# Order of the opening loads and the lift's product, the batch norm's aggregation, and the place of the low rows in the projection

### Which function is being tuned?

```python
h = concat([x, gx, gy], -1)                  # x: (32, 64, 64, 1)
v = (h @ p_w + p_b).transpose(0, 3, 1, 2)    # the lift, to 32 channels
for i in range(4):
    x1 = irfft2(kept_modes(rfft2(v)) * W[i]) # 24 x 12 modes, 32 x 32 mixing each
    x2 = einsum('bcxy,cd->bdxy', v, w_w[i]) + w_b[i]
    v = x1 + x2
    mean, var = v.mean((0, 2, 3)), v.var((0, 2, 3))
    v = (v - mean) * rsqrt(var + 1e-5) * bn_g[i] + bn_b[i]
    if i < 3: v = relu(v)
h = squeeze(einsum('bcxy,cu->bxyu', v, q_w) + q_b)
h = h + attention(layernorm(h))
h = h + mixture_of_experts(layernorm(h))
```

### What was edited?

Four weight blocks are loaded ahead of the constants, where two were. The lift's product (`liftt` with `params`) goes behind the first four mixing groups, in another bank (`PA[0]`), and TensorE then waits until VectorE has copied it. GpSimd's zeroing of `slots_x` waits for the first mixing group. The norm aggregates 48 records during the last pair of images (`three_quarters`) and 16 at the end, joins them as mean and mean square, and has TensorE average both in one product. The products of the low rows stand ahead of image 6 of the projection, where they stood behind image 7.

```diff
--- before.py
+++ after.py
@@ -345,7 +345,7 @@
                             if p == 0:
                                 sp.dma_start(dst[r + 4:r + 7], gv[c]).then_inc(pix_in[s], 16)
 
-            for i in range(2):
+            for i in range(4):
                 load_weights(0, i)
             for q in range(QG):
                 r = slice(q * CH, (q + 1) * CH)
@@ -358,8 +358,6 @@
             for dst, src in ((fxs, c_fxs), (fyw, c_fyw), (txs, c_txs), (tyx, c_tyx), (avg, c_avg)):
                 sp.dma_start(dst[:, :], src).then_inc(consts_in, 16)
             sp.dma_start(qb[:, :], q_b.rearrange("(a c) -> a c", a=1).broadcast_to([128, 1])).then_inc(consts_in, 16)
-            for i in range(2, 4):
-                load_weights(0, i)
 
             late_weights(0)
             for p in range(JN // 2):
@@ -468,7 +466,7 @@
             nz = SLOT_TILES * 64 // 2
             pool.memset(big[:, 0, 0:nz], 0.0).then_inc(zeroed, 1)
             pool.wait_ge(zeroed, 5)
-            pool.wait_ge(d_full, 1)
+            pool.wait_ge(w_used, 1)
             for h in range(2):
                 pool.dma_start(slots_x[h * SLOT_TILES * 64:(h + 1) * SLOT_TILES * 64, :].rearrange("(p r) n -> p (r n)", p=128),
                                big[:, 0, 0:nz]).then_inc(slots_zeroed, 16)
@@ -757,24 +755,35 @@
                         take(p, c, 1)
                         if c in (2, 5) and p < JN // 2 - 1:
                             turn(p + 1, c // 3)
+                        if p == JN // 2 - 1 and c == 2:
+                            three_quarters(l)
+
+            def three_quarters(l):
+                dve.wait_ge(stat_done, l * JN * NC + 48)
+                dve.bn_aggr(bn[:, 10:12], stats[:, 0:48, :]).then_inc(bn_chain, 1)
+                dve.wait_ge(bn_chain, l * 9 + 1)
+                dve.scalar_tensor_tensor(bn[:, 11:12], bn[:, 10:11], bn[:, 10:11], bn[:, 11:12], ALU.mult, ALU.add).then_inc(bn_chain, 1)
+                dve.wait_ge(bn_chain, l * 9 + 2)
+                dve.tensor_scalar(bn[:, 10:12], bn[:, 10:12], 0.75, None, ALU.mult).then_inc(bn_chain, 1)
 
             def norm(l):
-                n = [0]
+                n = [3]
 
                 def step(ins):
                     n[0] += 1
                     ins.then_inc(bn_chain, 1)
-                    dve.wait_ge(bn_chain, l * 5 + n[0])
+                    dve.wait_ge(bn_chain, l * 9 + n[0])
                 dve.wait_ge(stat_done, (l + 1) * JN * NC)
                 dve.sem_inc(dve_past, 1)
 
-                dve.bn_aggr(bn[:, 0:2], stats[:, :, :]).then_inc(bn_mm, 1)
-                dve.wait_ge(bn_mm, l * 4 + 2)
-                step(dve.tensor_tensor(bn[:, 3:4], bn[:, 0:1], PD[0][:, 0:1], ALU.subtract))
-                dve.scalar_tensor_tensor(bn[:, 3:4], bn[:, 3:4], bn[:, 3:4], bn[:, 1:2], ALU.mult, ALU.add).then_inc(bn_mm, 1)
+                step(dve.bn_aggr(bn[:, 0:2], stats[:, 48:64, :]))
+                step(dve.scalar_tensor_tensor(bn[:, 1:2], bn[:, 0:1], bn[:, 0:1], bn[:, 1:2], ALU.mult, ALU.add))
+                dve.scalar_tensor_tensor(bn[:, 0:2], bn[:, 0:2], 0.25, bn[:, 10:12], ALU.mult, ALU.add).then_inc(bn_mm, 1)
+                dve.wait_ge(bn_mm, l * 4 + 4)
                 step(dve.tensor_scalar(bn[:, 2:3], PD[0][:, 0:1], -1.0, None, ALU.mult))
-                dve.wait_ge(bn_mm, l * 4 + 4)
-                dve.tensor_scalar(bn[:, 4:5], PD[1][:, 1:2], EPS, None, ALU.add).then_inc(bn_sq, 1)
+                dve.scalar_tensor_tensor(bn[:, 3:4], bn[:, 2:3], bn[:, 2:3], PD[0][:, 1:2], ALU.mult, ALU.subtract).then_inc(dve_past, 1)
+                dve.wait_ge(dve_past, 2 * l + 2)
+                dve.tensor_scalar(bn[:, 4:5], bn[:, 3:4], -1.0, EPS, ALU.mult, ALU.add).then_inc(bn_sq, 1)
                 dve.wait_ge(bn_sq, 2 * l + 2)
                 step(dve.reciprocal(bn[:, 6:7], bn[:, 5:6]))
                 step(dve.tensor_tensor(bn[:, 8:9], bn[:, 6:7], cur[:, 129:130], ALU.mult))
@@ -805,7 +814,7 @@
                 g = gsum[:, k * KX:(k + 1) * KX].rearrange("p (h x) -> p h x", h=2).unsqueeze(3).to_broadcast([128, 2, 12, B])
                 dve.tensor_tensor(spec[:, k, 0:KX, :].rearrange("p (h x) b -> p h x b", h=2), src, g, ALU.add).then_inc(free, 1)
             dve.wait_ge(d_full, 2)
-            dve.tensor_copy(lmix, PD[1][:, 0:128]).then_inc(d_free, 1)
+            dve.tensor_copy(lmix, PA[0][:, 0:128]).then_inc(d_free, 1)
             dve.wait_ge(d_free, 4)
             dve.sem_inc(lmix_ready, 1)
             mixing(0)
@@ -824,7 +833,7 @@
                     dve.wait_ge(col_zero, 1)
                 forward(l)
 
-            chain = [5 * (LAYERS - 1)]
+            chain = [9 * (LAYERS - 1)]
 
             def then(ins):
                 chain[0] += 1
@@ -1166,11 +1175,6 @@
                                    stop=True)
                 mm.then_inc(full, 1)
 
-            pe.wait_ge(consts_in, NCONST)
-            for g in range(4):
-                mm = pe.matmul(PD[1][g * 32:(g + 1) * 32, 0:128], liftt[:, :], params[:, 0, 0:128], start=True, stop=True)
-            mm.then_inc(d_full, 1)
-
             def forward(l):
                 fa, fb, fc, fd = A0 + l * AL, B0 + l * BL, C0 + l * CL + CI, D0 + l * CL + CI
                 single = l == LAYERS - 2
@@ -1230,7 +1234,7 @@
                 pe.wait_ge(a_free, A0 + l * AL + 2)
                 pe.wait_ge(b_free, B0 + l * BL + 2)
                 pe.wait_ge(c_free, C0 + l * CL + 2)
-                pe.wait_ge(d_free, D0 + l * CL + 2)
+                pe.wait_ge(d_free, D0 + l * CL + (2 if l > 0 else 1))
                 for i in range(4):
                     pe.wait_ge(w_ready, l * STEPS + i + 1)
                     w = wslot[i].rearrange("p (x k n) -> p x k n", x=6, k=4)
@@ -1242,6 +1246,12 @@
                                 last = pe.matmul(banks[k * 32:(k + 1) * 32, o:o + 64], spec[r, k, kx, :], w[r, x_, k, :],
                                                  start=True, stop=True)
                     last.then_inc((w_used, w_used, pe_past, m_full)[i], 1)
+                if l == 0:
+                    pe.wait_ge(consts_in, NCONST)
+                    for g in range(QG):
+                        last = pe.matmul(PA[0][g * 32:(g + 1) * 32, 0:128], liftt[:, :], params[:, 0, 0:128], start=True, stop=True)
+                    last.then_inc(d_full, 1)
+                    pe.wait_ge(lmix_ready, 1)
                 for t in range(3):
                     if t > 0:
 
@@ -1329,9 +1339,7 @@
 
             def norm(l):
                 pe.wait_ge(bn_mm, l * 4 + 1)
-                pe.matmul(PD[0][:, 0:1], avg[:, :], bn[:, 0:1], start=True, stop=True).then_inc(bn_mm, 1)
-                pe.wait_ge(bn_mm, l * 4 + 3)
-                pe.matmul(PD[1][:, 1:2], avg[:, :], bn[:, 3:4], start=True, stop=True).then_inc(bn_mm, 1)
+                pe.matmul(PD[0][:, 0:2], avg[:, :], bn[:, 0:2], start=True, stop=True).then_inc(bn_mm, 3)
 
             mixing(0)
             inverse(0, True)
@@ -1406,6 +1414,11 @@
             pe.matmul(PD[0][:, 402:403], shift, qcol[:, 0:1], start=True, stop=True).then_inc(q_prep, 1)
 
             for j in range(JN):
+                if j == 6:
+                    turned_part(2)
+                    turned_part(3).then_inc(p1_full, 1)
+                    turned_part(4)
+                    turned_part(5).then_inc(p1_full, 1)
                 for c in range(NC):
                     if c % 4 == 0:
                         pe.wait_ge(b_free, j * 2 + b0 + c // 4 + 1)
@@ -1414,11 +1427,6 @@
                     pe.matmul(PB[c // 4][r:r + 32, :], qscaled[:, :], big[:, j, c * CW:(c + 1) * CW], start=True,
                               stop=True).then_inc(v_free, 1)
 
-
-            turned_part(2)
-            turned_part(3).then_inc(p1_full, 1)
-            turned_part(4)
-            turned_part(5).then_inc(p1_full, 1)
 
             pe.wait_ge(p1_ready, 2)
             for j in range(JN):
```

### What did one profiled run look like?

The page is one execution under the profiler, slowest core; times in us unless marked ns, Lnnn a source line. Parts: engine busy times, 40 slices in busy tenths (PEclk is TensorE's granted clock), DMA queues, the critical chain, the costliest instruction groups (busy, mean ns, idle before and its releaser), DMA issues.

```text
span 893.3 us, 24039 instructions
## 1 busy us (share of the span) xinstructions
PE 654.1 (73%) x10804; PEld 391.7 (44%) x10804; DVE 577.3 (65%) x761; ACT 317.7 (36%) x464; POOL 99.8 (11%) x136
## 2 busy tenths in 40 slices
PE   6469994667569993676579987997987998049900
PEld 4446662112345551111545545653824886037600
DVE  4247886897458876896478867994724668406511
ACT  1104555940115556910025558800441322006400
POOL 2000000000000000000000000000001000756675
PEclk9568997787789996787889998998988987569955
DMA  7400001000320000001300000003013300247612
GB/s 247 160 12 8 9 7 71 1 1 5 141 72 2 2 3 0 2 1 72 116 30 2 2 2 3 3 3 142 13 30 99 131 2 1 62 110 147 110 26 44
DMA packets 52345, 42.30 MB, mean 47 GB/s; under 512 B 40295, under 2 KB 46356, under 8 KB 51476
## 3 DMA queue, kind: packets, MB, share of 16 engines
q1 hardware_dynamic: 44788, 32.89, 12.3%
q0 software_dynamic: 3872, 6.82, 3.0%
q10 hardware_dynamic: 3584, 1.06, 0.5%
HBM read 32.36 MB, written 8.39 MB: 46 GB/s over the span
## 4 chain that ended last, share of the span: by engine, by line
PE 64%; DVE 17%; POOL 7%; issue 7%; SPq 3%; DMA 1%; ACT 1%; POOLq 0%; DVEq 0%
PE banks L1308 12%; PE banks L1289 7%; PE banks L1201 7%; PE banks L1216 6%; DVE pool L694 5%; PE banks L1298 4%; PE banks L1277 4%; DVE pool L683 4%; POOL slots_x L493 3%; POOL big L510 3%; PE banks L1185 3%; PE banks L1449 3%; PE banks L1369 2%; DVE pool L744 2%; PE banks L1414 2%
## 5 line engine op out<-in xcount | busy, mean ns | idle before, releaser
L538 ACT ACTIVATE big<-banks,cur 128x512 f32<-128x512 f32 x192 | 121.4, 683 | 175.6 <-PE banks L1308 175.6
L750 DVE BATCH_NORM_STATS2 pool<-big 128x6 f32<-128x512 f32 x192 | 120.7, 679 | 63.7 <-ACT big L538 63.7
L1308 PEld LDWEIGHTS banks<-tyx,pool 64*128 64x128 f32 x1536 | 98.3, 196 | 85.4 <-issue 78.6
L683 DVE STREAM_TRANSPOSE pool<-big 128x1024 f32<-128x1024 f32 x96 | 112.1, 1230 | 14.7 <-PE banks L1201 10.0
L1308 PE MATMUL banks<-tyx,pool 64*128 64x128 f32 x1536 | 117.3, 295 | 5.1 <-DVE pool L744 5.1
L1201 PE MATMUL banks<-pool,fyw 32*32 32x512 f32 x1536 | 74.4, 799 | 57.9 <-DVE pool L694 43.5
L524 ACT ACTIVATE big<-big,bn 128x1024 f32<-128x1024 f32 x96 | 109.0, 1230 | 2.2 <-DVEq L782 2.2
L744 DVE STREAM_TRANSPOSE pool<-banks 128x2048 f32<-128x2048 f32 x24 | 88.6, 3706 | 4.1 <-PE banks L1277 4.1
L483 POOL MEMSET big<- 1x2048 f32 (+3 forms) x6 | 4.3, 712 | 664.7 <-DMA pixels_out<-big 664.4
L1216 PE MATMUL banks<-pool,fxs 64*64 64x384 f32 x384 | 68.0, 832 | 9.2 <-DVEq L698 5.1
L1289 PE MATMUL banks<-big,cur 64*64 64x512 f32 x512 | 71.6, 630 | 2.6 <-DVE pool L744 2.6
(11 more groups left out here) (235 smaller groups left out, 748.9 us busy)
## 6 DMA issues: line engine op xcount, KB each, us to landing
pool<-in_L_tok_fw SPq DMA_DIRECT2D x24, 768.0 KB, 5.2
pool<-in_w_first SPq DMA_DIRECT2D x4, 1024.0 KB, 8.8
slots_x<-big POOLq DMA_DIRECT2D x2, 1536.0 KB, 7.7
pool<-slots_x SPq DMA_DIRECT2D x24, 128.0 KB, 2.6
slots_y<-big SPq DMA_DIRECT2D x48, 32.0 KB, 2.4
slots_y<-big POOLq DMA_DIRECT2D x48, 32.0 KB, 2.4
pool<-in_x SPq DMA_DIRECT2D x64, 8.0 KB
pool<-in_w_two ACTq DMA_DIRECT2D x16, 32.5 KB
```

What stands on the lines that cost most here:

```text
L538: act.activation(dst, P[c % 2].rearrange("p (h n) -> p h n", h=2), ACT.Identity, bias=cur[:, 128:129]).then_inc(free, 1)
L683: dve.transpose(vt[:, (2 * j + i // 2) % 3, o:o + 1024], big[:, j, i * 1024:(i + 1) * 1024]).then_inc(vt_ready, 1)
L750: dve.bn_stats(stats[:, (2 * p + a) * NC + c, :], src).then_inc(stat_done, 1)
L1308: last = pe.matmul(o, zt[m, p % 2, c * 4 + k, :], tyx[m, :], start=False, stop=(k == 3))
```

### How fast was the old version?

| what | value |
|---|---|
| profiled execution, time | 895.09 us |
| its span | 893.3 us |
| granted TensorE clock, mean of the span | 0.832 |
| PE, DVE, ACT, POOL busy | 73%, 65%, 36%, 11% |
| chain that ended last, by engine | PE 64%, DVE 17%, POOL 7%, issue 7%, SP's queue 3% |
| load of `fw`, a block of 768 KB, issue to landing | 5.2 us (median of 24) |
| zeroing of `slots_x`, 2 transfers of 1536 KB | 7.7 us (median) |

### What was predicted before the run?

The path was taken to run through SyncE's queue in the opening, the norm three times, and the projection's end: 3.5 + 4.4 + 2.4 = 10.3 us off 890.3, about 880.0, stated as 880.5, range 874 to 886.5.

### Faster or slower?

Change in run time: -0.59%.

The changed kernel takes 886.5 us (median of 22 runs, 882.58 to 891.99), the kernel before, timed beside it, 891.8 us (22 runs, 885.1 to 896.49). The ratio is 0.9941, with a 95% interval of 0.9923 to 0.9959: 5.3 us less (3.7 to 6.9), where 10.3 were forecast.

The account below looks back on a forecast made before the run.

Parts of the forecast that it names:

- the norm: Alone on the chain three times: shorter last aggregation and one matrix product fewer save 1.45 us each, 4.4 us in all.
- the opening: Start of the kernel: mixing no longer waits for the constants' last transfer, freeing up to 5.3 us; gain put at 3.5.
- the end of mixing: In the opening: hangs on the sixth weight block, asked for earlier but sharing the DMA engines with 3 MB of zeroing.
- the 1.27 that the forecast had kept on the path: In the opening: the lift product's own 1.27 us, which stays on the path when moved behind the first four mixing groups.
- the early one of 48: In the norm: early aggregation, about 2 us, falls where VectorE waits for ScalarE, and five more column steps absorb it.
- the forecast's 1.45: Saving per norm: aggregation about 0.6 us, one 0.60 us product gone with its hand-over, one small VectorE step added.
- The low rows: Projection's end: products moved to the seventh image leave transposes and copies 3.9 us to hide behind; 2.4 us go.
- The slower side: Zeroing delays blocks five and six beyond their gain, idle TensorE gets the low clock longer: 894 us; chance of slower 0.02.

### Why the forecast had the direction right and the size wrong

**What was measured.** The kernel got 5.3 us faster (ratio 0.9941, 0.9923 to 0.9959), not 10.3. The main cause of the gain is the norm: its three stretches, from the last aggregation's start to the first normed value, fell from 14.59 to 9.84 us, 4.75 less. The main cause of the shortfall is the opening, forecast at 3.5 us and worth 0.1 in the trace: the change alone in the opening measured 1.0018 of the kernel before (0.9994 to 1.0043). So the gain stayed within 1% (0.6%), which the forecast had held for less likely (0.40) than one over 1% (0.58).

**The opening: the step that failed.** The forecast had the end of mixing hang on the sixth weight block, and took 3.5 us as left over after that block and the fifth had shared the DMA engines with 3 MB of zeroing. Both halves of the step were wrong. Mixing did start 6.1 us earlier (23.31 for 29.40). But block six is not on the path, before or after: TensorE first reads it 2.6 to 3.1 us after its negation has ended (an estimate from the spacing of its products). It came 0.77 us earlier though asked for about 7 us earlier, and that cost nothing. What the end of mixing hangs on is TensorE's work and its stops, with every operand there. These were 2.46, 1.40 and 1.42 us and became 1.16, 6.33 and 2.17, 4.4 us more in all, while the DMA engines were busy all of the time (share 1.00 from 28 to 36 us). The lift's product, now inside mixing, took 1.1 us with its copy, near the 1.27 that the forecast had kept on the path. The forecast had no term for the stops.

With the zeroing held back until block six was in and nothing else altered, the stops were 1.42 and 1.66 us, the third was gone, and the first lift started at 52.53 us in place of 57.94. So the zeroing is shown to be what took the gain of this stretch. The whole kernel came to 0.9899 of the one before (0.9865 to 0.9932), which overlaps the changed kernel's interval. With the zeroing at its old place and the rest of the change kept, the long stop was gone as well (1.39 us) and the first lift came at 54.91. There mixing started 1.1 us later, and the last constant was issued at 29.30 us, not 21.85, with blocks five and six behind it, so that TensorE waited 0.9 us for block five.

The Trainium skill, page "DMA: Bandwidth & Descriptors", section "Issuing engines are not separate DMA queues", says that transfers started by different engines run on the same 16 DMA engines and interleave. The trace agrees: 402 GB/s from 28 to 36 us with GpSimd's and SyncE's transfers together, and the landing of the zeroing 11.6 us where it was 7.7.

The stops stand 128 matmul instructions with their 128 weight loads apart. The traces tie them to TensorE's own instructions: in the kernel before, the changed one and three variants of its opening, each of the 14 stops in mixing ended 1.3 to 1.9 us after a 16 KB packet of the instruction queue had landed. In the changed kernel the packet that ends the stop of 6.33 us started at 32.87 us, 6.0 us after TensorE had gone on, where the kernel before had 1.1 and 1.3 us; the packet itself took 0.94 us, no longer than before. That it stood behind the zeroing's packets in the meantime is the reading that fits; no row names what it waited for. The Trainium skill, page "Runtime: NRT & Kernel Launch", section "Instruction fetch mechanics", has instructions refilled by DMA in blocks of 16 KiB, 256 instructions, at a cost that is mostly hidden. The trace agrees with the block: packets of 16 KB, 128 + 128 instructions. The cost was not hidden here, and the measurement decides: 6.33 us with the DMA engines full, and 1.2 to 2.5 at the other stops of the two kernels.

**The norm: right in place and size.** The forecast had one aggregation of 16 records and one matrix product left on the chain, for 4.4 us in three norms; measured 4.75 in the traces. The aggregation of 16 records took 0.60 us, as estimated, and the early one of 48 (1.44 us) was hidden: the last record ended 2.04 us behind TensorE's last product with it and without it. Two small VectorE steps came in and not one; at 0.17 to 0.23 us each they fit into the 0.45 us that the forecast's 1.45 had left below the 1.30 of the aggregation and the 0.60 of the product, so that margin was luck. By itself the new norm measured 0.9972 (0.9947 to 0.9997).

**The low rows: the mechanism right, the size off.** The forecast was that two transposes and two copies vanish behind the last two images of the projection and give 2.4 us; measured 1.80. They did vanish from the path. But of the four groups of products that were moved, only 0.91 us had stood on it; the rest ran beneath the first transpose. Ahead of the last images they cost 1.73 us, all on the path, since TensorE sets the pace of the projection; the projection's products behind them took 0.2 us less. The term left out is 1.73 less 0.91 less 0.2, 0.6 us.

**The slower side.** The forecast's strongest way to a slower kernel was a zeroing that delays blocks five and six beyond their gain, with more time at the low clock. Block six lost nearly all of its head start, but was not waited for. What the zeroing delayed was TensorE's instructions, and that cost the opening's gain and no more; the granted clock from 28 to 36 us was 0.50 in both kernels.

**What stays open.** The three stretches add up to 6.65 us, 0.9925, inside the interval of the changed kernel. But the norm and the low rows without the opening, 6.3 to 6.9 us by their stretches, measured 0.9981, 0.9971 and 0.9957 in three comparisons, 1.7 to 3.8 us, each at a mean clock below the kernel before (0.8263 for 0.836, 0.8335 for 0.8376, 0.8336 for 0.8369). Beside the last, on the same chip, the whole change measured 0.9944, 0.13% away, so whole and part do not differ beyond chance. Some 1 to 5 us of what the stretches save may not reach the end. The one stretch seen to move without an edit is the last layer's mixing, 27.6 us where the clock stays at 1.00 and 33.9 where it falls to 0.50 some 2.5 us after the first product; that the change makes the second form likelier is argued, not shown.

### What carries over to other kernels?

When a transfer off the path is moved, ask what else comes through the DMA engines at that time, and count an engine's instructions among it: beside 3 MB of zeroing, TensorE's instructions came late enough to take 4.4 of the 6.1 us of earlier start, and one changed wait brought the next stage forward by 5.4. Before a transfer is put on the path, look for the instruction that reads it: block six was negated 0.04 us before TensorE went on, and was first read 2.6 us later. Work that is moved onto a busy engine costs its whole length there; take off first what of it ran hidden where it stood. And when single executions of one program differ by more than the gain, as by 6.3 us in one stretch here, compare stretches for the cause and many runs for the size.

### What did the runs show of the hardware that was not expected?

- TensorE stopped up to three times in mixing, 128 matmul instructions and their 128 weight loads apart, with no wait that the profile shows. Each of these stops, 14 in five traces, ended 1.3 to 1.9 us after a 16 KB packet of the instruction queue had landed. Eleven took 1.0 to 2.5 us; the other three, 3.54, 5.50 and 6.33, are of the two kernels in which the zeroing runs beside the fifth and sixth weight blocks.
- GpSimd's two transfers of 1.5 MB slowed the issue of SyncE's small ones, not only their landing: with the rest of the change kept, the last constant went out at 29.30 us with them at their old place and at 21.85 without.
- The same products, in the same program, ran at a granted clock of 1.00 in one execution (103 matmul instructions in 5 us) and fell to 0.50 in another (52). In both they began at 1.00, behind 1.62 us in which TensorE was idle.
